# The quantised feed-forward stage of a two-layer decoder on Trainium2: norms, maxima, clips and scalings moved between engines

## The diff under test

In the first stage VectorE keeps the statistics and takes the maxima over four sequences at once; GpSimd computes roots and offsets for four sequences at once; ScalarE normalises, in three portions between its work on the weights. In the second stage the clip of the activations goes to GpSimd, behind the zeroing of the 64 unused rows of the last chunk in all units, and VectorE takes one maximum over three chunks instead of one over each chunk. In the third stage ScalarE scales the last two of the six chunks; the clips stay on VectorE. The loops of VectorE in the second and of ScalarE in the third stage are written out. All stores count on one semaphore.

```diff
@@ -1475,8 +1475,11 @@
         with ExitStack() as part:
-            norm = Norm(part, nc, name, sem)
-
+            stats = sb("stats", [P, 2, 6], F32, part)
+            mean_var = sb("mean_var", [P, B, 2], F32, part)
+            var_eps = sb("var_eps", [P, B], F32, part)
+            rstd = sb("rstd", [P, B], F32, part)
+            offset = sb("offset", [P, B], F32, part)
             names = ("gate", "up", "down")
             shapes = dict(gate=[P, IC, D], up=[P, IC, D], down=[P, KC, I])
             raw = {n: sb(f"{n}_raw", shapes[n], F32, part) for n in names}
...
@@ -1534,15 +1537,32 @@
                     pool.memset(raw[n][last_rows:P, IC - 1, :], 1.0).then_inc(tails, 1)
                 pool.wait_ge(tails, 2)
-                def body(b, par, live):
-                    norm_rstd(pool, norm, k, b, par)
-                for start, count in halves:
-                    pipeline(pool, lambda t, phase, live: body(start + t, (start + phase) % 2, live),
-                             1, 4, count)
+                for u in range(UNITS):
+                    at = slice(U * u, U * u + U)
+                    pool.wait_ge(mean_done, U * u + U)
+                    pool.tensor_tensor(var_eps[:, at], mean_var[:, at, 1],
+                                       k.eps[:].broadcast_to([P, U]), ALU.add).then_inc(eps_added, 1)
+                    pool.wait_ge(eps_added, u + 1)
+                    pool.tensor_tensor(rstd[:, at], var_eps[:, at], k.minus_half[:, 0:U], ALU.pow
+                                       ).then_inc(rstd_done, 1)
+                    pool.wait_ge(rstd_done, u + 1)
+                    pool.tensor_tensor(offset[:, at], mean_var[:, at, 0], rstd[:, at], ALU.mult
+                                       ).then_inc(scaled_mean, 1)
+                    pool.wait_ge(scaled_mean, u + 1)
+                    pool.tensor_scalar(offset[:, at], offset[:, at], -1.0, None, ALU.mult
+                                       ).then_inc(offset_done, 1)
             @block.scalar
             def _(act):
+                def norms(first, last):
+                    for b in range(first, last):
+                        act.wait_ge(offset_done, b // U + 1)
+                        act.activation(xn_all[:, b // U, b % U * D:(b % U + 1) * D], x[:, b, :],
+                                       ACT.Identity, bias=offset[:, b:b + 1], scale=rstd[:, b:b + 1]
+                                       ).then_inc(xn_done, 1)
+
                 act.activation(exps[:], clips[:], ACT.Exp, scale=-1.0).then_inc(sig_exp, 1)
+                norms(0, B // 2)
                 for number, n in enumerate(names):
                     act.wait_ge(inverted, number + 1)
                     for c in range(shapes[n][1]):
@@ -1550,10 +1570,12 @@
                         last = act.activation(raw[n][:, c, :], raw[n][:, c, :], ACT.Copy, bias=ROUND,
                                               scale=inverse[n][:, c:c + 1])
                     last.then_inc(w_scaled, 1)
+                norms(B // 2, 3 * B // 4)
                 for number, n in enumerate(names):
                     act.wait_ge(clipped_w, number + 1)
                     act.activation(ints[n][:], raw[n][:], ACT.Copy, bias=-ROUND
                                    ).then_inc(ints_done, 1)
+                norms(3 * B // 4, B)
                 for i, (_, dst, r, w) in enumerate(turns):
                     act.wait_ge(turned, i + 1)
                     act.activation(dst, turn_banks[i % 4][0:r, 0:w], ACT.Copy).then_inc(copied, 1)
@@ -1584,29 +1606,18 @@
                     instruction.then_inc(chain, 1)
                     dve.wait_ge(chain, steps[0])
-                flat = xn_all[:].rearrange("p u (s d) -> p (u s) d", d=D)
-
-                def body(t, par, live):
-                    if live(0):
-                        norm_statistics(dve, norm, k, x, t, par)
-                    if live(1):
-                        b = t - 1
-                        dve.wait_ge(norm.rstd_done, b + 1)
-                        dve.tensor_scalar(seq(flat, b), seq(x, b), norm.mean_var[:, 1 - par, 0:1],
-                                          norm.rstd[:, 1 - par, :], ALU.subtract, ALU.mult
-                                          ).then_inc(xn_done, 1)
-                    if live(2):
-                        b = t - 2
-                        dve.wait_ge(xn_done, b + 1)
-                        dst = seq_max[:, b:b + 1] if isinstance(b, int) else seq_max[:, bass.ds(b, 1)]
-                        dve.tensor_reduce(dst, seq(flat, b), axis=AX.X, op=ALU.max,
-                                          apply_absolute_value=True).then_inc(xn_maxed, 1)
-
-                def norms(start, count):
-                    pipeline(dve, lambda t, phase, live: body(start + t, (start + phase) % 2, live),
-                             3, 4, count)
-
-                norms(*halves[0])
+                def statistics(first, last):
+                    for b in range(first, last):
+                        dve.bn_stats(stats[:, b % 2, :], x[:, b, :])
+                        dve.drain()
+                        dve.bn_aggr(mean_var[:, b, :], stats[:, b % 2, :]).then_inc(mean_done, 1)
+
+                def clip(number, n):
+                    dve.wait_ge(w_scaled, number + 1)
+                    dve.tensor_scalar(raw[n][:], raw[n][:], ROUND - QMAX - 1.0, ROUND + QMAX,
+                                      ALU.max, ALU.min).then_inc(clipped_w, 1)
+
+                statistics(0, B // 2)
                 for number, n in enumerate(names):
                     for i in ((0, 1), (2, 3), (4,))[number]:
                         dve.wait_ge(w_loads[i], 16)
@@ -1620,14 +1631,19 @@
                 dve.wait_ge(sig_exp, 1)
                 step(dve.tensor_scalar(exps[:], exps[:], 1.0, None, ALU.add))
                 step(dve.reciprocal(sig[:], exps[:]))
-                for number, n in enumerate(names):
-                    dve.wait_ge(w_scaled, number + 1)
-                    dve.tensor_scalar(raw[n][:], raw[n][:], ROUND - QMAX - 1.0, ROUND + QMAX,
-                                      ALU.max, ALU.min).then_inc(clipped_w, 1)
-                norms(*halves[1])
+                statistics(B // 2, 3 * B // 4)
+                clip(0, "gate")
+                clip(1, "up")
+                statistics(3 * B // 4, B)
+                clip(2, "down")
+                for u in range(UNITS):
+                    dve.wait_ge(xn_done, U * u + U)
+                    dve.tensor_reduce(seq_max[:, U * u:U * u + U],
+                                      xn_all[:, u, :].rearrange("p (s d) -> p s d", d=D), axis=AX.X,
+                                      op=ALU.max, apply_absolute_value=True).then_inc(xn_maxed, 1)
                 dve.wait_ge(row_done, 1)
                 step(dve.tensor_copy(down_row[:], row_bank[:, 0:D]))
-                dve.wait_ge(xn_maxed, B)
+                dve.wait_ge(xn_maxed, UNITS)
                 whole_max(dve, 0, seq_max[:], row_bank[:, D:2 * D], x_maxed, x_turned, x_taken,
                           x_spread)
                 step(dve.tensor_scalar(act_scale[:, 0:1], row_bank[:, D + P:D + P + 1], sig[:, 0:1],
@@ -1639,7 +1655,7 @@
                 assert steps[0] < 200
         hidden = sb("hidden", [P, UNITS, IC * UT])
-        hidden_max = sb("hidden_max", [P, UNITS * IC])
+        hidden_max = sb("hidden_max", [P, UNITS * 2])
         with ExitStack() as part:
@@ -1689,6 +1705,15 @@
                 pipeline(pe, body, 4, 2, UNITS)
                 whole_max(pe, 1, None, max_bank, h_maxed, h_turned, h_taken, h_spread)
+            @block.gpsimd
+            def _(pool):
+                pool.memset(hidden[rows(IC - 1):P, :, (IC - 1) * UT:IC * UT], 0.0).then_inc(zeroed, 1)
+                pool.wait_ge(zeroed, 1)
+                for u in range(UNITS):
+                    pool.wait_ge(scaled, u + 1)
+                    pool.tensor_scalar(xn_all[:, u, :], xn_all[:, u, :], ROUND - QMAX - 1.0,
+                                       ROUND + QMAX, ALU.max, ALU.min).then_inc(clipped, 1)
+
             @block.scalar
             def _(act):
                 def body(t, par, live):
@@ -1734,42 +1759,27 @@
             @block.vector
             def _(dve):
-                dve.memset(hidden_max[:], 0.0).then_inc(zeroed, 1)
-                dve.wait_ge(zeroed, 1)
-
-                def body(t, par, live):
-                    if live(1):
-                        u = t - 1
-                        dve.wait_ge(scaled, u + 1)
-                        dve.tensor_scalar(unit(xn_all, u), unit(xn_all, u), ROUND - QMAX - 1.0,
-                                          ROUND + QMAX, ALU.max, ALU.min).then_inc(clipped, 1)
-                    if live(3):
-                        u = t - 3
-                        for i in range(IC):
-                            n = IC * u + i
-                            r = rows(i)
-                            if isinstance(u, int):
```

(85 more changed lines are left out.)

## What the kernel has to compute

```
xn    = layernorm(x)                      # over the 256 features
sx    = sigmoid(clip_x) * max|xn| / 127   # one scale, maximum over the whole tensor
xq    = clip(round(xn / sx), -128, 127)
wq(w) = clip(round(w / sw), -128, 127)    # sw: one scale per row of w
h     = silu(xq @ gate) * (xq @ up)       # 704 wide, scales multiplied back
sh    = sigmoid(clip_down) * max|h| / 127 # again one maximum over everything
hq    = clip(round(h / sh), -128, 127)
out   = x + hq @ down                     # scales multiplied back
```

## Where the time went without the edit

| what | us |
|---|---|
| time, median of 3 runs | 1440.68 (1438.05 to 1443.99) |
| profiled execution: its own time | 1437.35 |
| profiled execution: span of the trace | 1435.6 |
| first stage, from its first statistics to its last maximum (VectorE) | 1244.22 to 1296.0 |
| second stage, first scaling to last chunk maximum | 1299.34 to 1373.8 |
| third stage, first scaling to the end | 1376.65 to 1435.6 |
| VectorE busy, of the 62 us from 1308 to 1370 | 59.52 |
| ScalarE busy in the same 62 us | 48.02 |
| TensorE busy in the same 62 us | 49.70 |
| six ScalarE scalings of 128x256 in a row (weight gate) | 2.50 |

### Its profile

The page is one execution under the profiler, slowest core; times in us unless marked ns, Lnnn a source line. Parts: engine busy times, 40 slices in busy tenths (PEclk is TensorE's granted clock), DMA queues, the critical chain, the costliest instruction groups (busy, mean ns, idle before and its releaser), DMA issues. The chain is left out here.

```text
span 1435.6 us, 43933 instructions
## 1 busy us (share of the span) xinstructions
PE 1192.8 (83%) x15329; PEld 937.9 (65%) x15334; DVE 1133.6 (79%) x2980; ACT 700.0 (49%) x1700; POOL 553.2 (39%) x1003
## 2 busy tenths in 40 slices
PE   2899999997996769689999999589999999415756
PEld 2677777775885757577777777477777777312323
DVE  4788888855997985568888888578888888596987
ACT  0455555552442122145555555367666776246733
POOL 3677777754226751232222212133232322240027
PEclk9999999997998559899999999799999999857978
DMA  8998000000110116300000000000000000100003
GB/s 276 374 343 291 0 0 0 2 2 27 45 40 23 63 71 191 100 22 14 15 15 15 15 8 3 16 16 16 11 15 15 15 15 6 62 0 1 1 15 103
DMA packets 80784, 81.07 MB, mean 56 GB/s; under 512 B 5617, under 2 KB 77041, under 8 KB 80369
## 3 DMA queue, kind: packets, MB, share of 16 engines
q1 hardware_dynamic: 70704, 65.75, 14.1%
q0 software_dynamic: 3072, 8.39, 1.8%
q10 hardware_dynamic: 6912, 5.71, 1.2%
HBM read 31.87 MB, written 47.97 MB: 56 GB/s over the span
## 5 line engine op out<-in xcount | busy, mean ns | idle before, releaser
L498 DVE TENSOR_REDUCE l0a_neg_max<-l0a_scores 128x4 f32<-128x512 f32 x128 | 79.5, 684 | 21.5 <-PE l0a_scores L371 21.4
L806 POOL TENSOR_SCALAR_AFFINE_SELECT l0a_probs_t<-l0a_probs_t 128x512 f32<-128x512 f32 x128 | 95.4, 745 | 0.0
L498 DVE TENSOR_REDUCE l1x_neg_max<-l1x_scores 128x4 f32<-128x512 f32 x128 | 82.2, 685 | 15.8 <-PE l1x_scores L359 15.8
L797 POOL TENSOR_TENSOR l0a_by_sin<-l0a_qk,tables 128x256 f32<-128x256 f32 x64 | 57.2, 916 | 77.0 <-DVE l0a_qk L590 77.0
L498 DVE TENSOR_REDUCE l1a_neg_max<-l1a_scores 128x4 f32<-128x512 f32 x128 | 79.3, 683 | 6.3 <-PE l1a_scores L371 6.3
L797 POOL TENSOR_TENSOR l1x_by_sin<-l1x_qk,l_rope 128x256 f32<-128x256 f32 x64 | 45.1, 725 | 101.5 <-ACT l1x_qk L716 101.5
L513 DVE TENSOR_TENSOR l1a_probs_t<-l1a_probs_t,tables 128x512 f32<-128x512 f32 x128 | 82.3, 685 | 0.9 <-ACT l1a_probs_t L675 0.9
L675 ACT ACTIVATE l0a_probs_t<-l0a_scores 128x512 f32<-128x512 f32 x128 | 69.8, 614 | 21.7 <-PE l0a_scores L399 21.7
L135 POOL TENSOR_TENSOR l1a_var_eps<-l1a_mean_var,eps 128x1 f32<-128x1 f32 x32 | 6.1, 191 | 190.1 <-DVE l1a_mean_var L129 190.0
L675 ACT ACTIVATE l1a_probs_t<-l1a_scores 128x512 f32<-128x512 f32 x128 | 66.1, 603 | 21.8 <-PE l1a_scores L399 21.8
L1857 POOL TENSOR_TENSOR x_all<-x_all,l1f_addend 128x256 f32<-128x256 f32 (+1 forms) x32 | 36.4, 1160 | 100.9 <-DVE l1f_addend L1821 100.4
(11 more groups left out here) (398 smaller groups left out, 3964.3 us busy)
## 6 DMA issues: line engine op xcount, KB each, us to landing
rows_in<-zeros SPq DMA_DIRECT2D x16, 2048.0 KB, 17.4
l0f_xn<-rows_in SPq DMA_DIRECT2D x39, 128.0 KB, 2.3
rows_out<-l0f_y ACTq DMA_DIRECT2D x39, 128.0 KB, 2.0
l0x_c_t<-in_ctx_t SPq DMA_DIRECT2D x32, 128.0 KB, 2.1
l1x_c_t<-in_ctx_t SPq DMA_DIRECT2D x32, 128.0 KB, 2.1
out<-x_all SPq DMA_DIRECT2D x8, 512.0 KB, 2.9
x_all<-in_x SPq DMA_DIRECT2D x1, 3584.0 KB, 13.0
L_experts_sb<-in_L_experts SPq DMA_DIRECT2D x1, 2048.0 KB, 10.9
```

Source lines behind the costliest of these rows:

```text
L498: dve.tensor_reduce(neg_max[:, g, :], score_banks[g][:].rearrange("p (j s) -> p j s", j=4), axis=AX.X, op=ALU.max, negate=True).then_inc(m ...
L797: last = pool.tensor_tensor(dst[:, :, :, f, :], src[:, :, :, 1 - f, :], sin[:, :, f, :][:, :, None, :].broadcast_to([P, 2, H, HD // 2]), A ...
L806: pool.affine_select(probs_t[:, g, :, :], probs_t[:, g, :, :], [[0, 4], [1, S]], ALU.is_ge, 0.0, base=0, channel_multiplier=-1).then_inc(z ...
```

## A guess before measuring

VectorE was taken to bound the first and second stages, and a chain with scaling and clip the third. Savings of 12.5, zero and 4 us sum to 16.5 us, so 1424 us, range 1416 to 1433.

## Timing with the edit

The kernel now needs 1.0% less time.

| | before | after |
|---|---|---|
| time, median (us) | 1439.37 of 6 runs (1436.06 to 1443.99) | 1424.71 of 6 runs (1422.85 to 1428.12) |
| ratio to before, 95% interval | 1 | 0.9899 [0.9874, 0.9924] |
| span of the trace (us) | 1435.6 | 1421.1 |
| before the last sub-layer: its first statistics start at | 1244.22 | 1243.44 |
| first stage, first statistics to first scaling | 55.12 | 41.27 |

The kernel is faster by about 1.0%, or 14.7 us. The two spans differ by 14.5 us, and the lower four rows of the table add up to that: 0.78 before the sub-layer, 13.85 in its first stage, a loss of 2.95 in its second and 2.82 in its third. The 0.78 is no part of the gain: the code before the sub-layer is the same in all kernels here, and the sub-layer began between 1242.84 and 1247.68 us in their seven traces. So the stages are compared by their own lengths.

The account below looks back on a forecast made before the run.

Parts of the forecast that it names:

- joined maxima: First stage: VectorE taking maxima over several sequences at once gives about 1.5 us more.
- the waits at the turns of the old loops: First stage: waits at the turns of the loops, counted as 1 to 2 us of the gain.
- ScalarE's last portion: First stage: ScalarE's last normalisations should be ready about when VectorE reaches the last maxima.
- This term: First stage: ScalarE takes the normalisations at about 0.42 us each, so 13 us, where it is mostly idle.
- the start: Second stage: GpSimd's zeroing before its first clip costs some 4 us, and nothing else can start.
- the saving: Second stage: VectorE loses clips and joins maxima, 0.8 us per unit, some 5 us; wider last maximum costs 1 us.
- the chain: Third stage: scaling then clip, about 1 us shorter every two units and at the start, 4 us.
- The way to a slower kernel: Second stage: GpSimd's clips pace it at over 10 us per unit, first-stage gain halved, 1446 us; chance of slower 0.04.

## Afterwards

### Why the forecast came out, and which terms were off

The change came to 1424.71 us where 1424 was forecast, from 1439.37. The direction and the place of the gain were right. That the total agrees so well is partly luck. The three stages were forecast at 12.5 us less, no change, and 4 us less, 16.5 in all, and measured at 13.85 less, 2.95 more and 2.82 less, 13.72 in all: the first error makes up for part of the other two. The rest of the agreement comes from elsewhere: 0.78 us of the traces' difference lie before the changed sub-layer, and the forecast was counted from 1440.68 us, the median of three runs, where six runs gave 1439.37.

**The main cause is the first stage: 32 normalisations left VectorE, which sets its length.** The forecast said that VectorE bounds it, working almost without a gap, and that taking the normalisations off it is worth 9.6 us. With the first stage alone changed the kernel took 1426.92 us, ratio 0.9904 [0.9887, 0.9921], against 0.9899 [0.9874, 0.9924] for the whole change. With the normalisations alone put back on VectorE it took 1435.4 us, and the first stage was 50.86 us in place of 41.27: 9.6 us. The other 4.3 us of the stage were forecast at about 3: joined maxima and the waits at the turns of the old loops. The maxima took 9.10 us for all eight units, where 32 single ones at 0.33 from start to start are 10.6; so these are about 1.5 us, as forecast. This timeline of VectorE in the changed kernel shows how close the stage now is to its own work, and where it begins to wait for something else. ScalarE's last portion and the copy behind it follow, and at the end VectorE's copy of the same row in the kernel with the normalisations put back on VectorE:

```profile
1271.37 9.10 DVE L1641 TENSOR_REDUCE l1f_seq_max<-l1f_xn_all 128x4 f32<-128x1024 f32 x8
1281.32 0.42 DVE L1645 COPY l1f_down_row<-l1f_row_bank 128x256 f32<-128x256 f32 x1 [0.84 <-PE l1f_row_bank L1594]
...
1273.63 4.03 ACT L1560 ACTIVATE l1f_xn_all<-x_all,l1f_offset,l1f_rstd 128x256 f32<-128x256 f32 x8
1277.57 1.38 ACT L1581 ACTIVATE l1f_gate_t<-l1f_turn 128x704 bf16<-128x704 bf16 x2
...
1294.24 0.41 DVE L1645 COPY l1f_down_row<-l1f_row_bank 128x256 f32<-128x256 f32 x1
```

The eight maxima follow each other without a wait for the normalisations, as was forecast for ScalarE's last portion. ScalarE took about 0.50 us for a normalisation (4.03 us for the last eight) and not 0.42, and 16 us in all and not 13. This term was sized too low, and it is not quite free: behind the maxima VectorE waits 0.84 us for a row that TensorE makes only after ScalarE has copied the transposed weights, and these copies come behind ScalarE's last eight normalisations. With the normalisations back on VectorE the row was copied without a wait. So of the 10.34 us of busy time that came back to VectorE in that kernel, only 9.6 were lost. How the 4.3 us split was not tried by a run.

**In the second stage the start was under-sized.** The forecast set some 4 us of zeroing ahead of GpSimd's first clip against a saving of 5 us less 1 on VectorE, and counted zero. The zeroing took 3.51 us, near the estimate of 4. But the forecast put no number on the clip itself at this place: GpSimd takes 3.62 us where VectorE took 0.69, and the first unit waits for both. So the first silu came 14.47 us after the first scaling, not 9.25: 5.2 us later. With the first two clips on VectorE and the zeroing behind them the first silu was back at 9.25, the stage took 74.58 us and the kernel 1419.34, ratio to before 0.9859 [0.9838, 0.988]. The second missed term is the saving: VectorE's work in the loop, from the second unit on, fell from 56.83 to 53.54 us, 3.3 and not 4 net of the wider last maximum. (The next instruction began 1.66 us after the start of a wide maximum, as forecast, though the row that this was read from says 1.74.) The forecast took the clip off all eight units, but the first three clips of the kernel before ran while VectorE was waiting anyway, ahead of its first product at 1309.44. The first unit was 8.39 us in the kernel before and 9.18 in the changed one; with the old second stage behind the new first stage it was also 9.20. The granted clock was 0.78 in these two and 0.86 in the kernel before, so that part is not laid to the change.

**In the third stage the chain was over-sized.** The forecast was 1 us less for every two units and at the start, 4 us in all; the stage became 2.8 us shorter. The scaling in the chain fell by 1.04 us, from 2.33 to 1.29, but the clip behind it rose from 1.41 to 1.91. In the kernel before, GpSimd's add that begins at that point ended inside the longer scaling, whose two parts took 2.41 us there and 1.94 at the start of the stage, without an add. Now it ends inside the clip. The timeline of the changed kernel shows both, VectorE and then GpSimd, and behind them the same pair in the kernel before:

```profile
1376.49 1.28 DVE L1816 TENSOR_SCALAR l1f_hidden<-l1f_hidden,l1f_act_inverse 128x2048 f32<-128x2048 f32 x1
1377.80 1.90 DVE L1822 TENSOR_SCALAR l1f_hidden<-l1f_hidden 128x2560 f32<-128x2560 f32 x1
...
1376.65 1.69 POOL L1879 TENSOR_TENSOR x_all<-x_all,l1f_addend 128x256 f32<-128x256 f32 x1
...
1389.49 2.41 DVE L1807 TENSOR_SCALAR l1f_hidden<-l1f_hidden,l1f_act_inverse 128x2560 f32<-128x2560 f32 x2
1389.65 1.96 POOL L1857 TENSOR_TENSOR x_all<-x_all,l1f_addend 128x256 f32<-128x256 f32 x1 [0.78 <-DVE l1f_addend L1821]
```

The first clip of the stage, with no add beside it, took 1.49 us; this one 1.90, and the add ran 0.54 us into it. That the add holds the clip is read from such pairs; no run took the add away. Per two units the chain so became about 0.5 us shorter, not 1. At the start of the stage it was about 0.5 us as well: the first clip began 1.35 us after the first scaling, and 1.87 in the kernel before.

**The way to a slower kernel did not come.** It was that GpSimd's clips, slowed by VectorE, would set the pace at over 10 us per unit. They took 3.62 us each in the middle of the loop, where a unit takes 7.3 to 7.5 us, with VectorE busy nearly all the time.

### What to carry to other kernels

Where one engine is busy without gaps up to a barrier, an operation moved off it can return nearly its own duration, if the engine that takes it finishes before the last step that stays: here 9.6 us for 32 small operations, though ScalarE needed more time for them. What that engine does behind the moved work counts too: here a row that came 0.84 us late. Before a step goes to a slower engine, price the first of its kind separately from the loop: inside the loop GpSimd's clip was hidden, but in front of the first unit it and the zeroing stood in the open for 5.2 us. Housekeeping such as zeroing belongs behind the first work that others wait for; here it also held up the engine beside it.

### What the runs showed of the hardware

A clip of 128x1024 float32 values (maximum and minimum in one instruction) took 0.69 us on VectorE and 3.62 us on GpSimd, five times as long; GpSimd's zeroing of 64x4096 took 3.51 us.

VectorE's clip did not run beside GpSimd's zeroing: begun 1.20 us after the zeroing's start, it ended 0.55 us after the zeroing's end and took 2.86 us in place of 0.69, and it took 0.69 again when the zeroing came later. This agrees with the page "SBUF — State Buffer" of the Trainium skill, section "SBUF: two separate sides", which says that VectorE's two-port instructions and GpSimd's take their shared pair of ports as an exclusive lock, and whichever starts second stands still until the first is done. VectorE's products and maxima of the second stage show no such stretching: maxima of 128x1536 took 1.74 and 1.75 us with a clip of GpSimd under way and without one, and two products in a row 1.45 and 1.39.

A whole stage without a change in its code differed by 2 us between two traces (58.95 and 60.96 us), with TensorE's mean granted clock at 0.76 and 0.70; effects of that size are told here only from stages at like clocks or from single instructions.
